# A graph network on one core: the order of the two count products of a tile

### What does this kernel compute?

```python
# first layer, for each edge e; idx_i, idx_j = src, dst
h = shifted_softplus(f_ij @ Wf1 + bf1)
W = (h @ Wf2 + bf2) * rcut_ij[:, None]
x_ij = jnp.concatenate([s2 * W[:, :2 * F], ...], axis=1)   # products with the gathered rows
agg = jax.ops.segment_sum(x_ij, idx_i, num_segments=n)
...
# second layer, twice
out = segment_sum(h[s] * (dinv[s] * dinv[d])[:, None], d, n) + b
```

### What does the change do?

The product of 128 columns is issued first and that of 512 second; the semaphore goes to the second, as before. Operands and destinations are the same.

```diff
             def counts(p, q, j):
                 dhot = node[:, q, j, D:ROW].bitcast(BF16)
-                add(psN[:, 0, :], khot[:, p, j, :], dhot[:, 0:D])
-                add(psN[:, 1, 0:HALF - D], khot[:, p, j, :], dhot[:, D:HALF]).then_inc(summed, 1)
+                add(psN[:, 1, 0:HALF - D], khot[:, p, j, :], dhot[:, D:HALF])
+                add(psN[:, 0, :], khot[:, p, j, :], dhot[:, 0:D]).then_inc(summed, 1)
```

### Where does the old version spend its time?

How to read it: one execution, slowest core, us unless ns; L and a number is a source line. 1 busy time by engine, 2 the same in 40 slices (tenths; PEclk the granted TensorE clock), 3 DMA queues, 4 the chain that set the end, 5 groups by cost and what they waited for, 6 DMA issues and landing times. The chain is left out here.

```text
span 747.9 us, 19652 instructions
## 1 busy us (share of the span) xinstructions
PE 669.8 (90%) x5602; PEld 494.8 (66%) x5602; DVE 590.7 (79%) x1680; ACT 500.5 (67%) x1427; POOL 438.1 (59%) x485
## 2 busy tenths in 40 slices
PE   0487648999999999999999999999999998989898
PEld 0486635767777777777777667777767777876543
DVE  9999727888888889888888888888888883857213
ACT  0599627778877887787788778788878864443240
POOL 5193467777767777677777667766777735600000
PEclk9999968999999999999999999999999999989999
DMA  7543025556446545545555554555555875763003
GB/s 217 190 177 138 24 78 175 183 151 193 154 143 193 160 144 166 185 146 153 167 176 148 164 176 152 158 164 172 147 169 173 146 81 171 144 121 56 0 1 137
DMA packets 34604, 108.25 MB, mean 145 GB/s; under 512 B 7933, under 2 KB 14448, under 8 KB 34328
## 3 DMA queue, kind: packets, MB, share of 16 engines
q0 software_dynamic: 21024, 82.40, 38.3%
q1 hardware_dynamic: 12882, 25.10, 11.8%
q10 hardware_dynamic: 672, 0.43, 0.2%
HBM read 91.81 MB, written 9.54 MB: 136 GB/s over the span
## 5 line engine op out<-in xcount | busy, mean ns | idle before, releaser
L775 POOL DMA_INDIRECT loop_rec<-rec_dram,loop_stage x192 | 190.2, 990 | 95.9 <-issue 51.8
L1049 PE MATMUL loop_psA<-loop_prod,loop_shot 128*64 128x128 f32 x2604 | 205.2, 278 | 12.3 <-ACT loop_psA L854 6.2
L837 ACT ACTIVATE loop_shot<-loop_hot,loop_rec 128x64 f32<-128x64 f32 x744 | 197.0, 337 | 24.9 <-DVE loop_hot L913 24.5
L781 POOL DMA_INDIRECT loop_node<-node_dram,loop_rec x186 | 179.9, 967 | 56.7 <-issue 49.3
L1049 PEld LDWEIGHTS loop_psA<-loop_prod,loop_shot 128*64 128x64 f32 x2604 | 160.5, 138 | 63.5 <-issue 47.1
L941 DVE SCALAR_TENSOR_TENSOR loop_along<-loop_node,loop_rec,loop_along 128x128 f32<-128x128 f32 x372 | 103.1, 345 | 31.0 <-ACT loop_along L844 31.0
L954 DVE TENSOR_TENSOR loop_prod<-loop_psW,loop_node 128x384 f32<-128x384 f32 x186 | 101.6, 546 | 0.0
L950 DVE TENSOR_TENSOR loop_prod<-loop_psW,loop_node 128x256 f32<-128x256 f32 x186 | 78.0, 419 | 17.6 <-PE loop_psW L1039 10.7
L1035 PE MATMUL loop_psW<-bias,ones 128*128 128x512 f32 x186 | 89.5, 481 | 2.2 <-DVE loop_hr L932 1.9
L1049 PE MATMUL loop_psN<-loop_node,loop_khot 128*128 128x512 bf16 x372 | 83.1, 305 | 0.0
L1049 PE MATMUL loop_psA<-loop_prod,loop_hot 128*64 128x128 f32 x372 | 81.0, 299 | 0.0
(11 more groups left out here) (253 smaller groups left out, 1119.5 us busy)
## 6 DMA issues: line engine op xcount, KB each, us to landing
end_swap<-AT SPq DMA_DIRECT2D x2, 1600.0 KB, 16.2
AT<-end_swap SPq DMA_DIRECT2D x2, 1600.0 KB, 16.2
loop_rec<-rec_dram,loop_stage POOLq DMA_INDIRECT x192
loop_node<-node_dram,loop_rec POOLq DMA_INDIRECT x186
rec_dram<-sort_REC SPq DMA_DIRECT2D x1, 2656.2 KB
node_dram<-sort_X SPq DMA_DIRECT2D x10, 256.0 KB, 2.9
sort_X<-in_x_dram SPq DMA_DIRECT2D x1, 2304.0 KB
end_X<-in_x_dram SPq DMA_DIRECT2D x1, 2304.0 KB
```

The costliest lines, as they stand in the source:

```text
L775: pool.indirect_dma_start(out=rec[:, q, j, :], out_offset=None, in_=rec_dram, in_offset=bass.IndirectOffsetOnAxis(ap=stage[:, q, j:j + 1], ...
L781: pool.indirect_dma_start(out=node[:, q, j, :], out_offset=None, in_=node_dram, in_offset=bass.IndirectOffsetOnAxis(ap=rec[:, q, j, DST:DS ...
L837: last = act.activation(shot[:, p, j, c, :], hot[:, p, j, :], ACT.Copy, scale=rec[:, q, j, CO + c:CO + c + 1])
L1049: return pe.matmul(dst, left, right, start=False, stop=False, skip_group_check=True)
```

### How long did it take before?

| what | before |
|---|---|
| time, median of 3 runs | 750.56 us |
| the profiled execution: time, span | 749.81 us, 747.9 us |
| busy: TensorE, its weight loads | 669.8 us (90%), 494.8 us (66%) |
| busy: VectorE, ScalarE, GpSimd | 590.7 us (79%), 500.5 us (67%), 438.1 us (59%) |
| the two count products, first to last start | 117.9 to 620.8 us |

### What happened to the run time?

Faster: a run takes 0.76% less time than it did.

The changed kernel takes 745.15 us, the median of 5 runs (742.98 to 745.48), against 750.54 us (749.21 to 751.99, 5 runs) for the kernel before on the same chip. The ratio is 0.9924, 95% interval 0.9904 to 0.9944: faster by 5.4 us. The forecast was 738.5 us, a gain of 12 us.

The account below looks back on a forecast made before the run. TensorE was taken to bound the edge loop. A net 42 to 82 ns per tile, likeliest about 72, times 186 tiles gave 13.4 us; less a tenth lost to waits, 12 us: 738.5 us, range 734 to 750 us.

Parts of the forecast that it names:

- That TensorE bounds the loop: Edge loop: TensorE, busy 97.98 of 100 us (VectorE 88.47, ScalarE 79.58), bounds; shortening its turn of a tile shortens the loop.
- That the weight load of the bias product was uncovered, and that the swap would cover it: Bias product's load, 190 ns, can hide only behind 57 ns; the long product's 227 ns ahead of it would cover it.
- The size of that wait, 82 ns: Bias product's record, 476 ns against 394 ns for the next of its shape; 82 ns read as wait, all to go.
- The price of the second load of the keys: Second one-hot key load, 97 ns, now behind the short product's 57 ns: 40 ns uncovered at most, perhaps none.
- That a tenth of it would be lost to waits: TensorE's waits around emptying of sums and VectorE's 88% take a tenth of the likeliest 13.4 us, leaving 12 us.
- the 8.3 us of waits in 400 us: TensorE's waits for other engines ahead of the sums, called small and mostly around the emptying of sums.
- The way to the other side: Bias product's 82 ns stay, 40 ns per tile are added: 7.4 us, so 758 us; chance of slower 0.07.

### Why was the prediction right about the weight load and wrong about what it is worth?

The forecast was 738.5 us; 745.15 us were measured, 5.4 us less than before where 12 us were forecast. The main cause of the measured outcome: the fp32 weight load of the bias product no longer stands behind a product of 128 columns, which frees 56 ns of TensorE in each of 186 tiles, 10.4 us, and about half of that is taken back by the tiles around and behind the 19 emptyings of the sums inside the loop, whose time other engines set. With the emptyings left out the same swap gave 9.6 us; with the bias product and its load made bf16 the kernel fell from 749.91 to 745.79 us in the old order, with no swap at all, and swapping there changed the time of an undisturbed tile by no more than 1 ns.

**That TensorE bounds the loop** was right for the undisturbed tiles, which became 56 or 57 ns shorter in every place of a step of three; it was wrong for the tiles around an emptying, as told below.

**That the weight load of the bias product was uncovered, and that the swap would cover it**, was right. From the first count product to the product behind the bias product it is 514 ns now, which is the sum of what these take (282 ns for the two count products in either order, as the kernels show in which the bias product is in bf16 too, and 232 ns, the usual distance between filter products); before it was 569 ns, 55 ns over the same sum. A load of 128 columns in fp32 lets products of a single column follow each other only every 111 or 112 ns, in the same trace: 55 ns more than the short product's 56. By the Trainium skill's page "TensorE: Matmul & The Clock Gate", section "LDWEIGHTS (loading the stationary operand)", a load takes its columns divided by 1.2, in ns: 107 ns for 128 columns, as an estimate 50 ns beyond the 57 ns of the short product. That agrees with the 55 ns and the 111 to 112 ns measured, while the load's record says 190 ns. The same page, section "Weight-path perf modes — Fast Weight Load (FWL) and DoubleRow", has loads of 128 weights faster unless their type is FP32; the records agree, 97 ns in bf16 and 190 ns in fp32, and with a bf16 load behind the short product the stall vanished.

**The size of that wait, 82 ns from the bias product's record of 476 ns against 394 ns**, was the first step that failed: 55 ns were there to be had. The bias product's record starts 28 ns behind the start of the short product, so the last 29 of its 57 ns of columns are counted in the bias product's record as well: 82 - 29 = 53 ns are a wait, close to the 55 by the starts. After the swap the record grew to 569 ns, mostly with no wait in it, because it then covers most of the 512-column product. The "Perfetto Trace Analysis" page of the Trainium skill, section "Tensor Engine Instruction (MATMUL, LD_WEIGHTS)", says that the end in such a record is estimated; here the start, too, was no measure of when the stream began.

**The price of the second load of the keys, 40 ns at most and likeliest 10**, came out as nothing. Between the starts of the two count products now lie 66 ns, 10 more than the short product takes; but before it was 226 ns, also 10 more than the long one takes (216 ns), so the swap adds nothing there. Net, 82 - 10 = 72 ns per tile were forecast and 56 are there, two errors that in part cancel: 13.4 us become 10.4 us.

**That a tenth of it would be lost to waits** was the second step that failed, and the larger one: the loop got 5.5 us shorter from its first sums to its last, so 4.9 of 10.4 us were lost. I had read the 8.3 us of waits in 400 us as their present cost. They should have been read as marks of places where another chain sets the time, at which a faster TensorE gains nothing. The first of these chains starts when a tile's counts end, goes through ScalarE's copy and clearing, and ends at the next sums, 1.83 us after the counts' start in both kernels; the swap doesn't move the counts' end (the two records together take 0.45 us in either order). The 19 distances from one tile's sums to the next's that hold an emptying changed by 0.04 us in sum. The second distance kept 37 ns on average; the third, where TensorE waits for the filter operand `hr` from VectorE, grew by 32 ns, and the fourth, where it waits for VectorE's products, by 21 ns: the four together gained nothing. With a part of VectorE's work left out, 0.8 us per step, the fourth came back (57 ns shorter each), and the swap was worth 7.1 us; only with the emptyings left out was it worth 9.6 us.

**The way to the other side, that the wait belongs to the step from bf16 to fp32 operands and stays**, didn't happen. In the new order that step is still there, with no wait.

### What carries over to other kernels?

In a run of products on TensorE, put the product with the most columns directly ahead of the longest weight load, above all where its weights are fp32 (190 ns by the record) and not bf16 (97 ns); the load that comes behind the short product in exchange must be short itself: here it was one of 97 ns by its record, and it cost nothing. Measure what a product costs by the distance of starts over a stretch in which all is streamed, not by one record against another: records overlap, and a start can stand ahead of the stream. And before multiplying a gain per tile by the number of tiles, count the tiles whose time runs from an event that the change doesn't move, through another engine, back to this one; those keep nothing, and a gain in the tile behind them can be lost again in the next: here the three distances from an emptying on got shorter by 7 ns together, where 168 were to be had.

### What did the runs show of the hardware that was not expected?

- The recorded start of a matmul of the other type class ran ahead of its stream. An fp32 product behind bf16 ones starts 28 ns behind the last bf16 product's start, be that one of 128 or of 512 columns; with the bias in bf16 the mark moved on to the next product, the first in fp32, while the bias product, bf16 behind bf16, started 0.29 us behind the counts' first start.
- A load of 128 fp32 columns costs much less than its record beyond the columns ahead of it: 55 ns where 190 - 57 = 133 would be uncovered. Products of one column with such loads (188 ns by the record) started every 111 or 112 ns.
- A bf16 load of 97 ns behind a product of 128 columns cost nothing that shows: with the bias in bf16 its product started 56 ns behind the short one's start. Between the two count products, which both load the keys, lie 10 ns more than the first one's columns take, be these 128 (66 and 56 ns) or 512 (226 and 216 ns).
